# One stage for heads and experts: each pair's outputs normalised at once, projection begun early

## Chip, core and metric

The kernel runs on one core of one Trainium2 chip. The metric is the device time of one execution in microseconds. Three runs of the kernel before gave 927.82, 929.8 and 932.02 us; the median is 929.8. The profiled execution took 926.06 us, of which the profile's span covers 924.2.

## What is computed

A block of three layers on x, (2, 512, 512) in float32, with residual additions:

1. Cross attention of the 1024 normalised rows over a context of 2 x 8192 keys with a mask.
2. Causal self attention with 16 heads of 32 (latent projections of 128), its output projection `W_o` (512 x 512), and the addition to x:

```
attn = softmax(where(causal, Q K^T / sqrt(32), -inf))
x = x + (attn V).reshape(B, S, 512) @ W_o
```

3. A mixture of 16 experts on the normalised rows xn. Logits are cosine similarities less a sigmoid of the gates; rows without a positive logit take their two best experts; the weights w are a softmax over the active experts. Then

```
q, k, v = sum over e of w[n, e] * (xn @ proj[e])      # each (512, 128) per batch
o = softmax(q k^T / sqrt(128)) v
x = x + sum over e of w[n, e] * (o @ o_proj[e])
```

Float32 products are formed from a rounded high part and a low part: a product is three matmuls (high x high, low x high, high x low).

## The kernel before

The kernel is one program with one instruction stream per engine, put together in blocks; between blocks all engines meet. `cross_attention` is the first block, then `latents_heads`, `experts` and `expert_attention`. The order of the work is the order in which each engine's code is written out; semaphores (`wait_ge`, `then_inc`) tie the engines together.

**Heads (`latents_heads`, from L777).** Rows are kept in NT = 8 tiles of 128. The sixteen heads run through a pipeline over k = 0 ... 17. In step k TensorE forms, for head k + 2, eight row matmuls (`row`, L992, 128 to 512 columns wide, two PSUM banks in turn) whose row maxima VectorE takes with the causal mask (`row_max`, L1229). The maxima are turned (`turn_max`, L999), copied as a high and a low row, and taken by GpSimd's DMA queue into the head's key tile (`max_rows`, L879). For head k TensorE forms the scores, already less the maximum, in six units (`unit`, L1010 and L1013), which ScalarE exponentiates (`probs`, L1135). For a pair of heads and one side b (batch) it forms the values (`value`, L1033): 64 partitions of a PSUM bank hold the outputs of the two heads, the other 64 the sums of the exponentials, repeated 32 times per head; s = 2 pair + b counts these, and bank s % 2 is used. Row matmul n waits until maximum n - 2 is read.

ScalarE then copies the outputs into `oT` (L1143) and the sums into `hb` (L1146). GpSimd's queue collects one row of `hb` per head into `sums` (`sums`, L913), a tile of 128 x 128 that holds all sums of all heads. The outputs stay without normalisation.

**Experts (`experts`, from L1264).** VectorE takes the reciprocal of `sums` (L1405), splits it, and TensorE spreads it over the tile with constant matrices (`spread_inv`, L1526). VectorE multiplies the outputs with it (`scaled`, L1417), ScalarE and VectorE form the high and the low part (L1367, L1422), TensorE projects (`output`, L1537, 12 matmuls of 512 columns per tile), VectorE adds to x and takes the statistics (`add`), ScalarE the root, VectorE normalises (`normed`, L1439), TensorE turns (`turn`, L1547) and ScalarE and VectorE split again (`norm_hi`, L1379; `norm_lo`, L1444); `logits` (L1554, L1556) follow. The order on TensorE is output(t), turn(t - 2), logits(t - 3). Then a loop over eight rounds of two experts: U = 16 units (L1592), each 12 matmuls of 384 columns, whose results VectorE accumulates into `y` with the expert's weight (L1515). The gate weights are worked out on VectorE from the logits (L1466 to L1508) while the first units run. Expert weights are loaded by SyncE's queue (L1331) and split by GpSimd (L1353 to L1358).

Of the kernel before, what the change touches and what calls it, by code (L numbers as in the profile page):

```python
# [13 lines left out]
P = 128  # L14
# [765 lines left out]
def latents_heads(nc, T, io):  # L780
# [9 lines left out]
    LOADS = 3 * 16  # L790

# [7 lines left out]
    with ExitStack() as ctx:  # L799
        m = Mem(nc, ctx)  # L800
        ps, x, ident, acc = T["ps"], T["x"], T["ident"], T["acc"]
        v = m.sb("v", [P, NT, D])
        xnT = v[:].rearrange("p t d -> p (t d)").rearrange("p (c r) -> p c r", c=DC)
        qkT = m.sb("head_qkT", [P, 4, DC, B * S], F32R)
        with ExitStack() as first:
            f = Mem(nc, first)
            aThi, aTlo = f.sb("accT_hi", [P, 2, DC, P], F32R), f.sb("accT_lo", [P, 2, DC, P], F32R)
        qk3 = [m.sb(f"qk3_{j}", [3 * DK + 2, 2, B * S], F32R) for j in range(HC)]
        with ExitStack() as first:
            whi2 = Mem(nc, first).sb("W_qk_hi", [P, 2, D], F32R)  # L810
        hb = m.sb("head_sum_rows", [P, 2, S])
        whi, wlo = [whi2[:, 0], whi2[:, 1], m.sb("W_v_hi", [P, D], F32R)[:]], [T["latent_lo"][:, 2 + n] for n in range(3)]
        tri, closed_r, ident_r = m.sb("tri", [P, S]), m.sb("closed", [P, P], F32R), m.sb("ident_twice", [P, 2, P], F32R)
        rmax, same = m.sb("head_max", [P, 2, NT]), m.sb("same", [P, HC * NT])
        wraw = acc[:, NT // 2:NT]
        oT = acc[:].rearrange("p t d -> p (t d)").rearrange("p (c r) -> p c r", c=DC)
# [3 lines left out]
        primed = m.sb("exp_primed", [P, 1])  # L820

        with ExitStack() as first:
            f = Mem(nc, first)
            lhi, llo = f.sb("lat_hi", [P, 2, B * S], F32R), f.sb("lat_lo", [P, 2, B * S], F32R)
            xn = f.sb("xn2", [P, XRING, D])
        pT = [m.sb(f"head_probsT{i}", [P, B, 1280])[:] for i in range(RING - 1)]
        pT.append(T["latent"][:].rearrange("p a d -> p (a d)").rearrange("p (b n) -> p b n", b=B))
        mrow = [[m.sb(f"max_row_{h}{j}", [NT, P], F32R) for h in ("hi", "lo")] for j in range(2)]
# [11 lines left out]
        ones_set, sums_in = m.sem("k_ones_set"), [m.sem("sums_in0"), m.sem("sums_in1")]  # L840
# [9 lines left out]

        def side(half):
            return slice(half * S, half * S + S)

        with nc.Block() as block:

            @block.sync
            def _(sp):
# [11 lines left out]
                for h in range(NH):  # L869
                    load(h)  # L870
# [725 lines left out]

# [279 lines left out]
```

## Time and profile before

| | us | remark |
|---|---|---|
| median of three runs | 929.8 | 927.82 to 932.02 |
| profiled execution | 926.06 | span 924.2 |
| TensorE busy | 863.8 | 93% of the span |
| VectorE busy | 466.7 | 50% |
| ScalarE busy | 244.7 | 26% |
| GpSimd busy | 274.0 | 30% |

PE is TensorE's matmuls, PEld its weight loads (they overlap), DVE is VectorE, ACT ScalarE, POOL GpSimd. A busy share is an average over stages with different limits. A line such as `[1.43 <-DVE head_max L1229]` means that the engine stood idle for 1.43 us before this instruction, until VectorE had written `head_max` at line 1229. PEclk is the granted clock of TensorE, 1.00 being 2.4 GHz and 0.50 being 1.2 GHz.

### The profile page before, as it was taken

The page shows a single profiled execution, that of the slowest core. Times are in us where ns is not written, and L with a number is a line of the kernel's source. Part 1 is how long each engine was busy: PE and PEld are TensorE (multiplying, and loading weights), DVE is VectorE, ACT ScalarE, POOL GpSimd, SP SyncE. Part 2 cuts the span into 40 slices and gives each one's busy share as a digit, 9 for nine tenths or more (in the row PEclk, how much of TensorE's full clock was granted, in tenths as well). Part 3 has the DMA queues.
Part 4 walks back from the last instruction along what each step waited for, and adds up shares of the span by engine and source line. Part 5 has one row for each costly group of instructions (what it writes and reads, how often), then busy time and mean ns, then how long its engine had stood idle before and what let it go on. Part 6 is the DMA issues. An engine that isn't in the chain of part 4 may idle for free. (4 is left out here: it accounts for less than half of the span.)

```text
span 924.2 us, 13449 instructions
## 1 busy us (share of the span) xinstructions
PE 863.8 (93%) x4723; PEld 722.0 (78%) x4723; DVE 466.7 (50%) x1021; ACT 244.7 (26%) x518; POOL 274.0 (30%) x240
## 2 busy tenths in 40 slices
PE   6888999999998997999939799999999999899997
PEld 5667888888877665555527699999999999877885
DVE  5845444444445566566328772222222222357777
ACT  4333232332332464566613400000000000043221
POOL 0019632223203201223222214253352442012333
PEclk9999999999999999999969889999999999999999
DMA  8223211111100154555131101212113110000001
GB/s 338 83 103 103 80 36 46 57 45 57 45 0 1 46 113 94 105 105 117 25 89 52 28 19 57 79 45 80 56 45 91 45 45 0 0 1 1 24 23 46
DMA packets 48713, 56.09 MB, mean 61 GB/s; under 512 B 4761, under 2 KB 33313, under 8 KB 48161
## 3 DMA queue, kind: packets, MB, share of 16 engines
q1 hardware_dynamic: 46624, 55.37, 20.7%
q0 software_dynamic: 2048, 0.20, 0.2%
q8 instruction: 23, 0.38, 0.2%
q14 instruction: 18, 0.14, 0.0%
HBM read 40.68 MB, written 2.10 MB: 46 GB/s over the span
## 5 line engine op out<-in xcount | busy, mean ns | idle before, releaser
L1515 DVE SCALAR_TENSOR_TENSOR acc<-ps,w,acc 128x384 f32<-128x384 f32 x128 | 78.6, 618 | 181.1 <-PE ps L1592 180.6
L1592 PE MATMUL ps<-expert_hi,xn3T_hi 128*128 128x384 f32 x256 | 87.6, 342 | 0.0
L1592 PE MATMUL ps<-expert_hi,xn3T_lo 128*128 128x384 f32 x256 | 87.4, 341 | 0.0
L1592 PE MATMUL ps<-expert_lo,xn3T_hi 128*128 128x384 f32 x256 | 87.4, 341 | 0.0
L1592 PE MATMUL ps<-Wv_hi,xn3T_hi 128*128 128x384 f32 x256 | 85.6, 334 | 0.0
L1592 PE MATMUL ps<-Wv_hi,xn3T_lo 128*128 128x384 f32 x256 | 85.6, 334 | 0.0
L1592 PE MATMUL ps<-Wv_lo,xn3T_hi 128*128 128x384 f32 x256 | 85.6, 334 | 0.0
L1229 DVE CUSTOM_DVE_ANT_0 ps<-ps,tri 128x128 f32<-128x128 f32 (+3 forms) x128 | 62.0, 508 | 37.2 <-PE ps L992 36.9
L1806 DVE SCALAR_TENSOR_TENSOR x<-ps,w,x 128x512 f32<-128x512 f32 x96 | 68.3, 750 | 19.5 <-PE ps L1711 19.5
L1721 ACT COPY qkT<-ps 128x512 f32<-128x512 f32 x4 | 2.2, 594 | 261.6 <-PE ps L1662 261.6
L539 ACT ACTIVATE probs<-probs,shift 128x512 f32<-128x512 f32 x32 | 23.2, 724 | 143.0 <-DVE shift L728 143.0
L992 PE MATMUL ps<-qk 96*128 96x128 f32 (+3 forms) x128 | 48.4, 385 | 11.2 <-DVE head_max L1229 7.6
L434 PE MATMUL ps<-ctx_hi,probsT_hi 128*128 128x512 f32 x128 | 53.2, 416 | 3.7 <-issue 2.9
L1711 PE MATMUL ps<-O_hi,y_outT_hi 128*128 128x512 f32 x128 | 53.5, 418 | 2.0 <-ACT aside L1749 0.8
L413 PE MATMUL ps<-ctxT_hi,g_hi 128*128 128x512 f32 x128 | 50.6, 396 | 1.6 <-DVE ctxT_lo L714 1.6
L724 DVE CUSTOM_DVE_ANT_0 probs<-ps,mask_bias 128x512 f32<-128x512 f32 x32 | 22.1, 691 | 57.6 <-PE ps L413 57.6
L434 PE MATMUL ps<-ctx_lo,probsT_hi 128*128 128x512 f32 x128 | 51.1, 399 | 0.0
L413 PE MATMUL ps<-ctxT_hi,g_lo 128*128 128x512 f32 x128 | 51.0, 398 | 0.0
L434 PE MATMUL ps<-ctx_hi,probsT_lo 128*128 128x512 f32 x128 | 50.8, 397 | 0.0
L1711 PE MATMUL ps<-O_lo,y_outT_hi 128*128 128x512 f32 x128 | 50.5, 395 | 0.0
L1711 PE MATMUL ps<-O_hi,y_outT_lo 128*128 128x512 f32 x128 | 50.4, 394 | 0.0
L413 PE MATMUL ps<-ctxT_lo,g_hi 128*128 128x512 f32 x128 | 50.3, 393 | 0.0
(322 smaller groups left out, 2087.9 us busy)
## 6 DMA issues: line engine op xcount, KB each, us to landing
qk<-head_qkT SPq DMA_DIRECT2D x48, 256.0 KB, 4.5
ctx_raw<-in_ctx_dram SPq DMA_DIRECT2D x10, 1024.0 KB, 5.4
expert_raw<-in_qp_dram SPq DMA_DIRECT2D x16, 256.0 KB, 3.0
expert_raw<-in_kp_dram SPq DMA_DIRECT2D x16, 256.0 KB, 3.4
expert_raw<-in_vp_dram SPq DMA_DIRECT2D x16, 256.0 KB, 4.0
expert_out_raw<-in_op_dram SPq DMA_DIRECT2D x16, 256.0 KB, 4.5
x<-in_x_dram SPq DMA_DIRECT2D x2, 1024.0 KB, 11.1
mask_rows_a<-in_mask_dram SPq DMA_DIRECT2D x2, 1024.0 KB, 13.6
```

What stands on the lines that cost most here:

```text
L413: ins = pe.matmul(ps[:, SCORE + u % 2], a[:, d, tile(u)], b[:, s, d], start=n == 0, stop=n == 3 * DC - 1)
L434: ins = pe.matmul(ps[:, PV + u % 2], a[:, u % 2, k * P:(k + 1) * P], b[:, s, k], start=n == 0, stop=n == 3 * KC - 1)
L539: act.activation(p[:, u % 2], p[:, u % 2], ACT.Exp, bias=shift[:, u, bass.ds(r, 1)], scale=1.0, accum_out=rsum[:, u, bass.ds(r, 1)]).then_ ...
L724: dve.tensor_tensor_reduce(out=p[:, u % 2], in0=ps[:, SCORE + u % 2], in1=bias[:, u % QT], scale=1.0, scalar=LOWEST, op0=ALU.add, op1=ALU.max,
L992: pe.matmul(ps[:, ROW + t % 2, 0:(q + 1) * P], qk3[j][0:3 * DK, 0, t * P:(t + 1) * P], qk3[j][0:3 * DK, 1, b * S:b * S + (q + 1) * P], sta ...
L1229: dve.tensor_tensor_reduce(out=ps[:, ROW + t % 2, 0:n], in0=ps[:, ROW + t % 2, 0:n], in1=tri[:, S - n:S], scale=1.0, scalar=LOWEST, op0=AL ...
L1515: dve.scalar_tensor_tensor(out=y[:, t], in0=ps[:, (t + 4) % 8, 0:Q3], scalar=w[:, t, bass.ds(r * 2 + (j - 2), 1)], in1=y[:, t], op0=ALU.mu ...
L1592: ins = pe.matmul(ps[:, (t + 4) % 8, 0:Q3], a[:, d, tile(t)], b[j][:, d], start=i == 0, stop=i == 3 * DC - 1)
L1711: ins = pe.matmul(ps[:, UNIT + n % 3], a[:, t], b[:, e], start=i == 0, stop=i == 2)
L1721: act.copy(qkT[:, which, b * S:(b + 1) * S], ps[:, UNIT + which]).then_inc(qk_copied, 1)
L1806: dve.scalar_tensor_tensor(out=x[:, t], in0=ps[:, UNIT + n % 3], scalar=w[:, t, e:e + 1], in1=x[:, t], op0=ALU.mult, op1=ALU.add).then_inc ...
```

## The change

`latents_heads` and `experts` become one function and one block, `attention_and_experts`.

- The collection of the sums, the tile `sums`, the constant matrices `place` and the spreading are gone. For each s, VectorE takes the reciprocal of the 64 partitions of sums from PSUM straight into `hb`, at the partitions of the outputs (`invert`). For s = 0 ... 11 it stands in VectorE's queue behind `row_max(h, 5)` of head h = s + 4; the last four come behind the last maximum. ScalarE copies the outputs only.
- GpSimd multiplies the outputs, and forms the high and the low part (`normalise`), one s at a time, in step k = s + 3 behind max_rows(k).
- The projection waits per chunk of 128 channels for the pairs that it needs (`o_split`). It begins with the first three chunks of tiles 0 and 1.
- Its low and high outputs, and the turned rows of the third layer, lie in the tile that held Q and K of all heads; the expert weights' second raw tile lies over the latent weights, and there is one raw tile for the output weights where there were two. The expert weights' loads begin when the last values are through.
- On TensorE the first units of the first expert are put between the last turns and logits. The first round of the loop is written out. The first accumulation writes `y` instead of adding to zeros, and the memset goes. The column norms, the sigmoid and the function tables of ScalarE are prepared earlier.

The core of the diff:

```diff
+                sp.wait_ge(pv_ready, NS)
+                qkv = [io[n].rearrange("e (c p) h -> e p c h", p=P) for n in ("qp", "kp", "vp")]
+                with sp.Fori(1, E // 2 + 1) as r:
+                    for j in range(2):
+                        e = r * 2 + (j - 2)
+                        sp.wait_ge(split[j], r * 4)
+                        apart(sp, T["waited"])
+                        for n in range(3):
+                            sp.dma_start(raw[j][:, :, n], qkv[n][e]).then_inc(raw_in[j], 16)
+                        sp.wait_ge(split[1 - j], r * 4 + 4 * j)
+                        apart(sp, T["waited"])
+                        sp.dma_start(oraw[:], io["op"][e]).then_inc(raw_in[j], 16)
...
-                def sums(pair, b):
-                    s = pair * B + b
-                    pool.wait_ge(l_copied, s + 1)
-                    for i in range(2):
-                        h = 2 * pair + i
-                        row = (2 - 2 * (pair % 2) + i) * DK
-                        at = h * NT + b * QT
-                        pool.dma_start(T["sums"][at:at + QT], hb[row:row + 1, s % 2]).then_inc(sums_in[s % 2], 16)
+                def normalise(s):
+                    pair, b = divmod(s, B)
+                    c, at = pair // 2, slice(2 * (pair % 2) * DK, (2 * (pair % 2) + 2) * DK)
+                    pool.wait_ge(o_copied, s + 1)
+                    pool.wait_ge(l_inverted, s + 1)
+                    if s >= 1:
+                        pool.wait_ge(o_split, s)
+                    link(pool.tensor_tensor(oT[at, c, side(b)], oT[at, c, side(b)], hb[at, s % 2], ALU.mult))
+                    link(pool.tensor_copy(oThi[at, c, side(b)], oT[at, c, side(b)]))
+                    pool.tensor_tensor(oTlo[at, c, side(b)], oT[at, c, side(b)], oThi[at, c, side(b)].bitcast(F32),
+                                       ALU.subtract).then_inc(o_split, 1)
 
                 max_rows(0)
                 for k in range(1, NH + 3):
                     if k < NH:
                         max_rows(k)
                     if k >= 3:
-                        sums((k - 3) // B, (k - 3) % B)
-                for half in sums_in:
-                    pool.wait_ge(half, 16 * NH * B // 2)
+                        normalise(k - 3)
+                pool.wait_ge(o_split, NS)
...
                             pe.wait_ge(o_copied, s - 1)
-                            pe.wait_ge(l_copied, s - 1)
+                            pe.wait_ge(l_inverted, s - 1)
...
+                def output(t, chunks):
+                    o, wo = (oThi, oTlo), (T["Wohi"], T["Wolo"])
+                    if 0 in chunks and t >= 2:
+                        pe.wait_ge(x2_ready, t - 1)
+                    for d in chunks:
+                        pe.wait_ge(o_split, 4 * d + 3 + t // QT)
+                        for k, (a, b) in enumerate(halves):
+                            ins = pe.matmul(ps[:, OUT + t % 2], o[a][:, d, tile(t)], wo[b][:, d], start=d == 0 and k == 0,
+                                            stop=d == DC - 1 and k == 2)
+                    if DC - 1 in chunks:
+                        ins.then_inc(out_ready, 1)
...
+                pe.wait_ge(simsq_ready, 1)
+                pe.wait_ge(max_lo, NH)
+                for d in range(DC):
+                    ins = pe.matmul(ps[:, COLSQ, 0:E], T["ones"][:], simsq[:, d], start=d == 0, stop=d == DC - 1)
+                ins.then_inc(colsq_ready, 1)
+                pe.wait_ge(wo_split, 1)
+                output(0, range(DC - 1))
+                output(1, range(DC - 1))
+                output(0, (DC - 1,))
+                output(1, (DC - 1,))
+                pe.wait_ge(sim_split, 2)
+                pe.wait_ge(p_ready, NH * NU)
+                for t in range(2, NT):
+                    output(t, range(DC))
+                    turn(t - 2)
+                    if t >= 3:
+                        logits(t - 3)
+                pe.wait_ge(colsq_copied, 2)
+                logits(NT - 3)
+                expert(1, 0)
+                turn(NT - 2)
+                expert(1, 1)
+                turn(NT - 1)
+                logits(NT - 2)
+                expert(1, 2)
+                logits(NT - 1).then_inc(logits_ready, 1)
+                pe.wait_ge(x2_ready, NT)
+                pe.wait_ge(lo_ready, NT)
+                for n in range(3, U):
+                    if n == NT - 1:
+                        pe.wait_ge(logits_read, 1)
+                    expert(1, n)
+                with pe.Fori(2, E // 2 + 1) as r:
+                    for n in range(U):
+                        expert(r, n)
...
-                def output(pair, b):
-                    s = pair * B + b
-                    v0, l0 = 2 * (pair % 2) * DK, (2 - 2 * (pair % 2)) * DK
+                def output(s):
+                    pair, b = divmod(s, B)
+                    v0 = 2 * (pair % 2) * DK
                     act.wait_ge(pv_ready, s + 1)
                     if s == 0:
                         act.wait_ge(wo_split, 1)
                     act.copy(oT[v0:v0 + 2 * DK, pair // 2, side(b)], ps[v0:v0 + 2 * DK, PV + s % 2]).then_inc(o_copied, 1)
-                    if s >= 2:
-                        act.wait_ge(sums_in[s % 2], 32 * (s // 2))
-                    act.copy(hb[l0:l0 + 2 * DK, s % 2], ps[l0:l0 + 2 * DK, PV + s % 2]).then_inc(l_copied, 1)
...
+                def invert(s):
+                    pair, b = divmod(s, B)
+                    v0, l0 = 2 * (pair % 2) * DK, (2 - 2 * (pair % 2)) * DK
+                    dve.wait_ge(pv_ready, s + 1)
+                    if s >= 2:
+                        dve.wait_ge(o_split, s - 1)
+                    dve.reciprocal(hb[v0:v0 + 2 * DK, s % 2], ps[l0:l0 + 2 * DK, PV + s % 2]).then_inc(l_inverted, 1)
+
                 for h in range(2, NH):
                     row_max(h, 0)
                     row_max(h, 1)
                     max_low(h - 1)
                     for t in range(2, NT):
                         row_max(h, t)
+                        if t == 5 and h >= 4:
+                            invert(h - 4)
                 max_low(NH - 1)
+                for s in range(NH - 4, NH):
+                    invert(s)
```

## Rows read from the trace of the kernel before

**Rows 1.** Windows of five stretches: us, busy time (instructions) by engine, clock, DMA

```profile
402.70:409.80 7.10, 6.62 (x59) 4.17 (x55) 4.33 (x18) 4.21 (x10) 2.03 (x5) 1.00 0.54 111
465.40:479.50 14.10, 0.04 (x5) 0.01 (x1) 3.29 (x8) 1.16 (x2) 2.15 (x6) 0.59 0.12 25
479.50:532.20 52.70, 46.36 (x217) 38.22 (x217) 41.79 (x73) 19.45 (x45) 15.07 (x11) 0.86 0.25 71
532.20:551.00 18.80, 18.80 (x97) 18.80 (x98) 14.38 (x43) 0.31 (x1) 0.00 (x0) 0.89 0.03 10
550.80:803.00 252.20, 252.20 (x1443) 252.08 (x1441) 74.17 (x120) 0.00 (x0) 95.46 (x56) 1.00 0.17 50
```

**Rows 2.** Timeline of VectorE in one head: start, us, instruction, idle before

```profile
406.42 0.43 DVE L1229 CUSTOM_DVE_ANT_0 ps<-ps,tri 128x256 f32<-128x256 f32 x1 [0.86 <-PE ps L992]
406.89 0.57 DVE L1229 CUSTOM_DVE_ANT_0 ps<-ps,tri 128x384 f32<-128x384 f32 x1
```

**Rows 3.** Timeline of TensorE in the same head

```profile
407.66 0.30 PE L992 MATMUL ps<-qk 96*128 96x128 f32 x1
408.31 0.38 PE L992 MATMUL ps<-qk 96*128 96x256 f32 x1 [0.36 <-DVE head_max L1229]
```

**Rows 4.** VectorE's instruction groups by form, 470 to 545: busy us, mean ns

```profile
L1405 DVE RECIPROCAL sums_inv<-head_sums 128x128 f32<-128x128 f32 x1 | 0.9, 895 | 0.0
L1413 DVE TENSOR_TENSOR sums_inv_lo<-sums_inv_chunked,sums_inv_hi 128x512 fp32r<-128x512 f32 x1 | 0.7, 693 | 0.0
...
L1477 DVE TENSOR_TENSOR logits<-logits,inv_n 128x128 f32<-128x128 f32 x1 | 0.3, 293 | 0.0
...
L1472 DVE RECIPROCAL sig<-egate 128x16 f32<-128x16 f32 x1 | 0.3, 253 | 0.0
```

**Rows 5.** Timeline of TensorE: the turn of the maxima, four of sixteen

```profile
363.94 0.27 PE L999 MATMUL ps<-ident,head_max 128*8 128x128 f32 x1
...
372.88 0.28 PE L999 MATMUL ps<-ident,head_max 128*8 128x128 f32 x1
...
408.54 0.27 PE L999 MATMUL ps<-ident,head_max 128*8 128x128 f32 x1
...
451.16 0.27 PE L999 MATMUL ps<-ident,head_max 128*8 128x128 f32 x1 [0.50 <-DVE head_max L1229]
```

**Rows 6.** Timeline of ScalarE: the last two copies of outputs

```profile
463.35 0.58 ACT L1143 COPY acc<-ps 64x512 f32<-64x512 f32 x1 [0.52 <-PE ps L1033]
...
465.50 0.58 ACT L1143 COPY acc<-ps 64x512 f32<-64x512 f32 x1 [0.97 <-PE ps L1033]
```

**Rows 7.** GpSimd's instruction groups by form, 480 to 560

```profile
L1358 POOL TENSOR_TENSOR O_lo<-expert_out_raw,O_hi 128x512 f32 x3 | 3.9, 1285 | 0.5 <-POOL O_hi L1356 0.5
L1355 POOL TENSOR_TENSOR Wv_lo<-expert_raw,Wv_hi 128x1536 fp32r<-128x1536 f32 x1 | 3.4, 3416 | 0.1
...
L1356 POOL CAST O_hi<-expert_out_raw 128x512 f32 x3 | 2.5, 830 | 0.0
```

**Rows 8.** Timeline of TensorE behind two of its gaps

```profile
81.81 0.47 PE L434 MATMUL ps<-ctx_hi,probsT_hi 128*128 128x512 f32 x1 [2.93 <-issue]
...
525.61 0.86 PE L1547 MATMUL ps<-ident,xn 128*128 128x128 f32 x4 [4.27 <-DVE xn L1439]
```

**Rows 9.** Windows of three stretches, columns as in rows 1

```profile
82.20:85.60 3.40, 3.40 (x10) 2.63 (x9) 1.83 (x6) 2.44 (x6) 3.24 (x3) 0.50 0.91 266
...
365.50:368.90 3.40, 3.40 (x19) 1.31 (x12) 0.24 (x3) 0.21 (x1) 0.78 (x2) 0.50 0.61 118
...
526.00:536.20 10.20, 10.20 (x44) 10.06 (x43) 7.88 (x17) 3.89 (x10) 1.30 (x2) 0.50 0.36 104
```

**Rows 10.** Window of one projected tile, TensorE's L1537 alone

```profile
489.66:492.38 2.72, 2.72 (x12) 2.06 (x11) 1.00 0.00 0
```

**Rows 11.** Timeline of VectorE: one normalising

```profile
522.08 3.48 DVE L1439 TENSOR_SCALAR xn<-x,mv,rstd 128x512 f32<-128x512 f32 x1
```

More of the change, by code:

```diff
@@ new lines, in attention_and_experts @@
+        with ExitStack() as in_heads:
+            hb = Mem(nc, in_heads).sb("head_sum_rows", [P, 2, S])
+        whi = [m.sb("expert_hi", [P, DC, Q3], F32R)[:], T["Wohi"][:, :, 0:Q3]]
+        lhi_w, llo_w = [whi2[:, 0], whi2[:, 1], whiv[:]], [T["latent_lo"][:, 2 + n] for n in range(3)]
+        with ExitStack() as in_heads:
+            g = Mem(nc, in_heads)
+            tri, closed_r, ident_r = g.sb("tri", [P, S]), g.sb("closed", [P, P], F32R), g.sb("ident_twice", [P, 2, P], F32R)
+            rmax = g.sb("head_max", [P, 2, NT])
@@ L972, in group @@
                     for k, (a, b) in enumerate(halves):
-                        ins = pe.matmul(ps[:, GBANK[n]], w[a][which][:, c * P:(c + 1) * P], l[b][:, which, side(half)],
+                        ins = pe.matmul(ps[:, GBANK[n]], wl[a][which][:, c * P:(c + 1) * P], l[b][:, which, side(half)],
                                         start=k == 0, stop=k == 2)
@@ new lines, in turn, with logits @@
+                def turn(t):
+                    pe.wait_ge(xn3_ready, t + 1)
+                    if t >= 2:
+                        pe.wait_ge(lo_ready, t - 1)
+                    for d in range(DC):
+                        ins = pe.transpose(ps[:, X3_TURN + t % 2, d * P:(d + 1) * P], xn3[:, t, d * P:(d + 1) * P], ident[:])
+                    ins.then_inc(turned, 1)
+                def logits(t):
+                    pe.wait_ge(lo_ready, t + 1)
+                    for d in range(DC):
+                        pe.matmul(ps[:, LOGITS, 2 * t * E:2 * (t + 1) * E], xnhi[:, d, tile(t)],
+                                  simh[:, d].rearrange("p a e -> p (a e)"), start=d == 0, stop=False)
+                        ins = pe.matmul(ps[:, LOGITS, 2 * t * E:(2 * t + 1) * E], xnlo[:, d, tile(t)], simh[:, d, 0],
+                                        start=False, stop=d == DC - 1)
+                    return ins
@@ new lines, in expert @@
+                def expert(r, n):
+                    j, t = divmod(n, NT)
+                    if t == 0:
+                        pe.wait_ge(split[j], r * 4 + 2)
+                    pe.wait_ge(y_added, r * U + (n + 1 - NT))
+                    i = 0
+                    for d in range(DC):
+                        for a, b in ((xnhi, whi), (xnlo, whi), (xnhi, wlo)):
+                            ins = pe.matmul(ps[:, (Y + t) % 8, 0:Q3], a[:, d, tile(t)], b[j][:, d], start=i == 0,
+                                            stop=i == 3 * DC - 1)
+                            i += 1
+                    ins.then_inc(y_ready, 1)
@@ L1469, in _ @@
[L1469 to L1472 removed]
+                link(dve.tensor_scalar(norm_n, norm_n, 1e-12, None, ALU.max))
+                link(dve.reciprocal(inv_n, norm_n))
+                link(dve.tensor_scalar(norm_e, norm_e, 1e-12, None, ALU.max))
+                link(dve.reciprocal(inv_e, norm_e))
```

537 lines of the change are left out of this document (198 added, 339 removed).

## The prediction

> **What bounds the kernel now.** I read the page first for the shares: TensorE is busy for 93% of the span, so whatever moves the end has to move TensorE. Then I cut the span into stages with the windows view [rows 1]. In a steady head (402.7 to 409.8) TensorE is busy for 6.62 of 7.10 us and VectorE for 4.33: TensorE is nearly the bound, and VectorE has 2.8 us free, but scattered. Between 465.4 and 479.5 TensorE does nothing for 14.1 us: this is the end of one stage, the collection of the sums and the start of the next. From 479.5 to 532.2 it is busy for 46.36 of 52.7, at a mean clock of 0.86. From 532.2 it streams the experts without a gap, up to 803.0. The timeline of VectorE and TensorE in one head [rows 2, 3] then shows who waits: row_max 5 of the next head (256 wide) starts at 406.42, row_max 6 at 406.89, and TensorE's next row matmuls at 407.66 and 408.31 follow, the second after 0.36 us of waiting for head_max. A row matmul may run only two ahead of the maxima, as there are two banks for them. So this piece of VectorE's queue is on the path of the heads now, with about 0.1 us to spare at most, while its free time lies elsewhere (ahead of the 512-wide row 3 and of row 5).
>
> The change touches two places: it puts work into each head, and it takes away the gap and part of the stage behind it. I price both.
>
> **The reciprocals in the heads.** Each (pair, side) gets a reciprocal of 64x512 on VectorE, placed behind row_max(h, 5). For its price there are two reciprocals of more than a few elements [rows 4]: 128x128 takes 895 ns and 128x16 takes 253. The slope is (895 - 253) / 112 = 5.73 ns an element, so 512 elements take 895 + 384 x 5.73 = 3,095 ns: 3.1 us. Fewer partitions do not help, as the instruction goes by elements per partition. The bounds: an ordinary pass, (693 - 293) / 384 = 1.04 ns an element [rows 4], would make it 0.69 us, if a source in PSUM or the length changed everything; and nothing in the trace is dearer than 5.73 plus the fixed part. I take 3.1, because both rows are of this very operation.
>
> The Trainium skill (VectorE: DVE Perf Modes, First, the fixed hardware budget) says that the reciprocal is an iterative divide with a repeat count of 8. Eight passes of 1.04 ns would be 8.3 ns an element and 4.4 us here, estimated from that page; the row shows 5.73 ns, so 5.5 passes. The sum by it would be 12 x 1.3 = 15.6 us worse than by the row.
>
> How much of 3.1 us is on the path? All of it. The values of this pair are through (their last matmul lies before row matmul 5), so the reciprocal starts as row_max 5 ends, at 406.9 in the head shown. Row_max 6, until now at 406.89, starts at 410.0, TensorE's row 0 of the next head at 410.8 instead of 407.66 and row 1 at 411.4 instead of 408.31. What TensorE can do in between (row matmuls 6 and 7, the last unit) is issued by 407.7. After row 1 it has its 6.6 us of work as before. The head is 7.1 + 3.1 = 10.2 us long. The steady length is (451.16 - 408.54) / 6 = 7.10 [rows 5]. Reciprocals stand behind row_max 5 of heads 4 to 15, that is 12: 12 x 3.1 = 37.2 us. The other four come behind the last maxima and are counted below.
>
> Beside it, ScalarE loses a 64x512 copy per pair (0.58 us, like the ones at 463.35 and 465.50 [rows 6]); it is idle for 2.9 of the 7.10 us, so that is worth nothing. GpSimd loses the two issues of sums and gets three operations on 64x512; the 128x512 ones take 1.29 (subtract) and 0.83 (cast) [rows 7], so with the multiply 1.29 + 0.83 + 1.29 and short waits: 3.5 us, and up to 1 us less if 64 lanes were to count. With two issues of max rows it is 4.6 of 10.2 us. In its queue normalise(k - 3) stands ahead of max_rows(k + 1); the reciprocal is done as head k begins, GpSimd at 3.5 us into it, and the maxima are wanted some 10 us later. That hides. Without this cover it would be up to 3.5 us a head. The kernel's other new waits (o_split on VectorE, l_inverted on TensorE) refer to two pairs back and are met.
>
> **The clock in the heads.** TensorE then stands still for 3.1 us in every head, and after one row matmul of 128 columns for 0.6 more. The trace has only few such gaps: 2.93 us ahead of 81.81, and 4.27 ahead of 525.61 [rows 8]; both are followed by a granted clock of 0.50, for 82.2 to 85.6 and for 526.0 to 536.2 [rows 9]. A drop inside a head is there once: 365.5 to 368.9 at 0.50 [rows 9], and this head takes 372.88 - 363.94 = 8.94 us instead of 7.10 [rows 5]: 1.8 us. So each head may cost between 0 and 1.8 us more, 0 to 22 us in all. I take two heads in three, 8 drops, at 1.6 (a part of the slow stretch falls on idle time): 12.8 us.
>
> **The end of the heads and the projection.** All times here are those of the kernel before, as if the heads had not been lengthened. The last two pairs' values end at 463.3 and 465.4 (ScalarE's copies at 463.35 and 465.50 follow them [rows 6]), those before about 455.4 and 460.2. The four last reciprocals run 455.4 to 458.5, 460.2 to 463.3, 463.4 to 466.5 and 466.5 to 469.6. GpSimd at 3.5 us each ends 13 at 466.8, 14 at 470.3 and 15 at 473.8. TensorE meanwhile does the column squares (0.9 us at full clock) and three chunks of outputs 0 and 1. One output of 12 matmuls takes 2.72 us [rows 10], so 18 take 4.1: it reaches the last chunk at 470.4, as normalise 14 ends, and has both outputs at 471.8. Gone are the 14.1 us gap, the sixteen spreading matmuls and the scaling per tile.
>
> Then a tile costs TensorE 2.72 + 0.6 (turn) + 0.9 (logits) = 4.2 us, and VectorE, without scaling and the low half, 3.3 us (add 0.7, statistics 1.1, normalising 0.7, low half 0.7): TensorE bounds it. Laid out step by step, with 1 us of waiting for the first normalised tile, output 7 ends at 495.9 and the turn and logits behind it at 497.4. Logits 5 wait for VectorE until 499.2. With units 0, 1 and 2 of the first expert between the last turns and logits the logits are done at 509.6, and five more units of 2.10 us (252.2 us for 120 units, the last of rows 1) end at 520.2. Today the eight units of the first expert end at 551.0 [rows 1]. That is 30.8 us, if nothing collides.
>
> Two things do. GpSimd splits the first expert at 473.8 and the second once output 7 is done, and its subtraction of 128x1536 takes 3.4 us [rows 7]; VectorE's normalising that meets it takes 3.48 us [rows 11], where it is held until GpSimd is through, which is the 4.27 us gap of TensorE in [rows 8] too. The second collision stays in the new order: 3 us of waiting ahead of logits 5, and again a drop of the clock, 1.2 more, as dense units now follow. The first is new in this place, and costs between nothing and 4 us, depending on who gets there first: I take 2. So 30.8 - 6.2 = 24.6 us gained; both collisions at their full price with longer slow stretches leave 20.
>
> The gates: from the logits to the weights VectorE needs about 9.3 us, and the first accumulation 0.6; the ninth unit needs it after five units, 10.5 us. That is hidden with 0.6 us to spare; were VectorE blocked there, up to 1 us is lost. The memset of the accumulator (2.6 us) and the waits for norms were hidden before and gain nothing. From the second round on everything is as before, to the end.
>
> **The sum** against the profiled execution, 926.06 us (span 924.2): + 37.2 + 12.8 - 24.6 = + 25.4, so 951.5. The median of the runs, 929.8, lies 3.7 above this execution: 955.
>
> **Rivals.**
> A, the forecast: the reciprocals bound the heads, and the clock falls in most of them. 955 us; chance 0.50.
> B, the same without the clock: 929.8 + 37.2 - 24.6 = 942. For it: waits of 1.3 to 1.6 us in the trace mostly passed without a drop. Against it: both gaps of about 3 us and more had one. 0.20.
> C, the clock falls in each of 12 heads at 1.8, and the collisions take their full price: 929.8 + 37.2 + 21.7 - 20 = 969. 0.12.
> D, the other side: a long reciprocal out of PSUM is no dearer than an ordinary pass. Then 12 x 0.69 = 8.3 us go into the heads, no gap is long enough for the clock, and 24.6 come back: 913.5. It decides at 24.6 / 12 = 2.05 us: below it the change wins. Against it speaks the 895 ns of the 128x128 [rows 4]. 0.10. A price close to 2.05 would mean no change: 0.03.
> E, eight passes: 4.4 us each, 955 + 15.6 = 971. 0.05. The page named above would have it so; the row speaks against it.
>
> **The range.** A alone spans 946 to 964. To hold eight in ten it takes in B and most of C: 936 to 968. I count 0.5% (4.6 us) as what a measurement can tell from no change. Faster 0.10, same 0.03, slower 0.87.
>
> **What would show it.** Right: a VectorE RECIPROCAL of 64x512 sixteen times near 3.1 us; turns of the maxima 10 to 12 us apart instead of 7.1; TensorE waiting about 3 us per head for head_max; a granted clock of 0.50 in most heads; output matmuls directly behind the last values. It is wrong if the reciprocals take under 2 us, if the distance of the heads grows by less than the reciprocal (then VectorE's free time did take it in), if the clock stays at 1.00 in the heads, or if the time between the last value and the end of the first expert's eight units, 85.6 us now, is not near 61.

## The result, and the profile after

The changed kernel takes 975.47 us (median of four runs, 973.95 to 979.69), the kernel before, in runs taken beside it, 928.81 us. The ratio is 1.0517 with a 95% interval of 1.049 to 1.0544: slower by 46.7 us. The forecast was 955 us with a range of 936 to 968. The direction was right, the time lies 7.5 us above the range.

The profiled execution of the changed kernel took 979.69 us, that of before 926.06: 53.6 us more. The medians differ by 46.7, so about 7 us of these 53.6 belong to the two executions that were profiled and not to the change. I cut both at the same four events, so that every part is a difference of two timeline times ("the last value matmul" is the last of the heads' value matmuls):

| stretch | before | after | difference |
|---|---|---|---|
| start to the fourth turn of the maxima | 363.94 | 367.00 | +3.1 |
| fourth turn to the last (12 heads) | 87.22 | 153.95 | +66.7 |
| last turn to the end of the last value matmul | 14.26 | 17.80 | +3.5 |
| from there to the second expert's first matmul | 85.59 | 66.27 | -19.3 |
| all that follows | | | -0.4 |

The turns are those of [rows 5]. What became long shows in the page's groups (line, operation, count, busy and mean; behind the bar the idle time of the engine ahead of them and its releaser):

```profile
L1087 PE MATMUL ps<-qk 96*128 96x128 f32 (+3 forms) x128 | 58.6, 466 | 43.1 <-DVE head_max L1429 40.2
...
L1461 DVE RECIPROCAL head_sum_rows<-ps 64x512 f32<-64x512 f32 x16 | 53.7, 3355 | 8.1 <-PE ps L1128 7.6
```

A reciprocal of 64x512 takes 3,355 ns, and TensorE stands for 43.1 us ahead of row matmuls. VectorE's timeline in one head shows the reciprocal where the prediction had put it, between the maxima of 256 and of 384 columns, which stood back to back in [rows 2]:

```profile
413.08 0.43 DVE L1429 CUSTOM_DVE_ANT_0 ps<-ps,tri 128x256 f32<-128x256 f32 x1 [1.09 <-PE ps L1087]
...
413.60 3.35 DVE L1461 RECIPROCAL head_sum_rows<-ps 64x512 f32<-64x512 f32 x1
416.88 0.53 DVE L1429 CUSTOM_DVE_ANT_0 ps<-ps,tri 128x384 f32<-128x384 f32 x1
```

TensorE's timeline of the same head: the turns L1094 are 13.38 us apart, where they were 7.1 [rows 5], and where [rows 3] had one wait of 0.36 there are now two, 3.18 and 0.28:

```profile
405.24 0.42 PE L1094 MATMUL ps<-ident,head_max 128*8 128x128 f32 x1
...
417.66 0.30 PE L1087 MATMUL ps<-qk 96*128 96x128 f32 x1 [3.18 <-DVE head_max L1429]
418.24 0.58 PE L1087 MATMUL ps<-qk 96*128 96x256 f32 x1 [0.28 <-DVE head_max L1429]
418.62 0.41 PE L1094 MATMUL ps<-ident,head_max 128*8 128x128 f32 x1
```

A wait of 3.5 us does not make 13 out of 7. The windows of the changed kernel (busy and count of each engine, then the granted clock, columns as in [rows 1]) show the rest:

```profile
353.00:370.00 17.00, 16.47 (x61) 13.68 (x65) 11.18 (x43) 8.21 (x17) 3.09 (x6) 0.51 0.36 75
376.80:383.80 7.00, 5.42 (x24) 2.62 (x24) 3.69 (x12) 1.36 (x3) 4.16 (x5) 0.53 0.46 95
383.80:390.50 6.70, 3.97 (x35) 2.57 (x31) 4.95 (x8) 2.42 (x5) 0.00 (x0) 0.98 0.19 42
...
418.20:421.70 3.50, 3.46 (x15) 2.12 (x19) 1.66 (x7) 1.35 (x3) 3.06 (x5) 0.51 0.38 80
...
520.95:538.75 17.80, 17.36 (x158) 8.85 (x158) 9.46 (x4) 8.96 (x18) 8.38 (x11) 0.82 0.01 1
538.75:605.02 66.27, 57.38 (x298) 51.47 (x297) 44.55 (x95) 14.74 (x39) 21.11 (x15) 0.87 0.22 60
```

In most heads one stretch of about 7 us runs near the half clock (0.53) and the next at 0.98. The single drop inside a head of before [rows 9] was read as 3.4 us long; these are twice as long. Two of the heads have a low stretch of only about 3.5 us (from 418.2, shown, and from 482.9), and these are the two with periods of 12.0 us; all periods (distances of two turns) from the fourth turn on are 12.0 to 13.6 us. The first line is the stretch ahead of the fourth turn, at 0.51 before any reciprocal has run (the first starts at 374.11). This stretch also differs between executions of identical code: the fourth turn is at 367.00 here, at 363.89 and 368.36 in two experiments that have the same code up to there. So I don't count its 3.1 us as shown to come from the change.

Behind the last value matmul the gap of 14.1 us of [rows 1] is gone: the waits of TensorE over 0.6 us up to the second expert are now

```profile
546.14 0.70 PE L1199 MATMUL ps<-Wv_hi,head_qkT 128*128 128x512 f32 x2 [0.71 <-DVE x L1477]
552.38 1.11 PE L1209 MATMUL ps<-ident,acc 128*128 128x128 f32 x4 [3.22 <-DVE acc L1486]
581.13 0.37 PE L1216 MATMUL ps<-sim_halves,head_qkT 128*128 128x32 f32 x1 [4.96 <-DVE head_qkT L1491]
```

The two long ones are the collisions of the prediction. VectorE's normalising, 0.55 us elsewhere, takes as long as GpSimd's subtraction beside it (first VectorE's timeline, then GpSimd's):

```profile
548.86 3.47 DVE L1486 TENSOR_SCALAR acc<-x,mv,rstd 128x512 f32<-128x512 f32 x1
...
576.91 3.48 DVE L1486 TENSOR_SCALAR acc<-x,mv,rstd 128x512 f32<-128x512 f32 x1
```

```profile
548.62 3.43 POOL L1011 TENSOR_TENSOR expert_lo<-expert_raw,expert_hi 128x1536 fp32r<-128x1536 f32 x1
...
576.68 3.42 POOL L1011 TENSOR_TENSOR Wv_lo<-expert_raw,Wv_hi 128x1536 fp32r<-128x1536 f32 x1
```

### The profile page after: what moved, and what is told of

It reads as the page before. It is cut to its first block and busy times, and to the rows that moved or that the text cites. A ratio compares the mean times of both kernels' runs of the same rounds, so it can differ in the third digit from the quotient of the medians.

```text
span 977.9 us, 13374 instructions
## 1 busy us (share of the span) xinstructions
PE 893.6 (91%) x4707; PEld 736.2 (75%) x4707; DVE 505.8 (52%) x1012; ACT 233.8 (24%) x496; POOL 305.6 (31%) x251
## 5 line engine op out<-in xcount | busy, mean ns | idle before, releaser
L1230 PE MATMUL ps<-expert_hi,head_qkT 128*128 128x384 f32 x512 | 132.1, 339 | 0.0
L1230 PE MATMUL ps<-Wv_hi,head_qkT 128*128 128x384 f32 x512 | 131.5, 338 | 0.0
L1087 PE MATMUL ps<-qk 96*128 96x128 f32 (+3 forms) x128 | 58.6, 466 | 43.1 <-DVE head_max L1429 40.2
L1230 PEld LDWEIGHTS ps<-expert_hi,head_qkT 128*128 128x128 f32 x512 | 93.9, 191 | 0.0
L1230 PEld LDWEIGHTS ps<-Wv_hi,head_qkT 128*128 128x128 f32 x512 | 93.1, 188 | 0.0
L1230 PE MATMUL ps<-Wv_lo,head_qkT 128*128 128x384 f32 x256 | 86.5, 338 | 0.0
L1230 PE MATMUL ps<-expert_lo,head_qkT 128*128 128x384 f32 x256 | 86.5, 338 | 0.0
L1087 PEld LDWEIGHTS ps<-qk 96*128 96x128 f32 x128 | 30.4, 238 | 70.8 <-issue 53.6
L1461 DVE RECIPROCAL head_sum_rows<-ps 64x512 f32<-64x512 f32 x16 | 53.7, 3355 | 8.1 <-PE ps L1128 7.6
L1128 PE MATMUL ps<-head_probsT,v 128*32 128x512 f32 (+3 forms) x176 | 57.3, 587 | 0.0
L1128 PE MATMUL ps<-head_probsT,ones 128*32 128x512 f32 (+3 forms) x176 | 57.3, 587 | 0.0
## 6 DMA issues: line engine op xcount, KB each, us to landing
mask_rows_a<-in_mask_dram SPq DMA_DIRECT2D x2, 1024.0 KB, 14.1
```

Of the source, the lines that this page charges most:

```text
L1087: pe.matmul(ps[:, ROW + t % 2, 0:(q + 1) * P], qk3[j][0:3 * DK, 0, t * P:(t + 1) * P], qk3[j][0:3 * DK, 1, b * S:b * S + (q + 1) * P], sta ...
L1128: ins = pe.matmul(ps[quarter * DK:(quarter + 1) * DK, PV + s % 2, kt * P:S], lhsT, pT[h % RING][:, b, at:at + wide], start=kt == 0, stop=k ...
L1230: ins = pe.matmul(ps[:, (Y + t) % 8, 0:Q3], a[:, d, tile(t)], b[j][:, d], start=i == 0, stop=i == 3 * DC - 1)
L1461: dve.reciprocal(hb[v0:v0 + 2 * DK, s % 2], ps[l0:l0 + 2 * DK, PV + s % 2]).then_inc(l_inverted, 1)
```

## The experiments

Periods below are distances of the turns of the maxima in the profiled execution; "12 heads" is fourth turn to last, "the transition" the end of the last value matmul to the second expert's first matmul. In the changed kernel they are 153.95 and 66.27 us, before 87.22 and 85.59. All ratios are to the kernel before, run beside each experiment.

**The heads' part alone.** The kernel before, with sixteen reciprocals of 64x512 that nothing but a reuse of the buffer waits for, in the same place of VectorE's queue, one head later:

```diff
                         row_max(h, t)
+                        if t == 5 and h >= 5:
+                            invert(h - 5)   # dve.reciprocal(hb[v0:v0 + 64, s % 2], hb[l0:l0 + 64, s % 2])
```

> The kernel before with one thing added: sixteen reciprocals of 64x512 from the copied sums in SBUF (results unused), behind row_max 5 of heads 5 to 15, the last five behind the last maximum. Theory (this alone makes the heads long): 11 heads of about 12.8 us instead of 7.1, so 929 + 11 x 5.7 = 992 us and up to 10 us more where the last five delay the next stage's start. Rival (the heads are long because of the change's GpSimd work or its waits): heads under 8 us, below 945 us. It also gives the price of this reciprocal from SBUF, 3.1 to 3.4 us.

Measured: 991.65 us, ratio 1.0687 (1.0657 to 1.0717), so +63.2 us against 928.49 beside it. The periods are 10.6 to 13.4 us, mostly near 12.9, with the same wait of TensorE:

```profile
409.34 0.30 PE L992 MATMUL ps<-qk 96*128 96x128 f32 x1 [3.18 <-DVE head_max L1230]
```

So the lengthened heads follow from one instruction in this place; the other parts of the change are not needed for them. By the medians the rest of the change brings about 63.2 - 46.7 = 16.5 us back; about, because here eleven reciprocals stand in the heads and in the changed kernel twelve. The source does not matter either: from SBUF the reciprocal takes 3,343 ns, from PSUM 3,355.

**A copy in its place.** The output is then multiplied with the sums instead of their inverses.

```diff
-                    dve.reciprocal(hb[v0:v0 + 2 * DK, s % 2], ps[l0:l0 + 2 * DK, PV + s % 2])
+                    dve.tensor_copy(hb[v0:v0 + 2 * DK, s % 2], ps[l0:l0 + 2 * DK, PV + s % 2])
```

> The changed kernel with an ordinary copy of 64x512 in the place of each of the sixteen reciprocals, same waits, same place in VectorE's queue (so the outputs are multiplied by the sums instead of divided). Theory (the length of the reciprocal sits on the path of every head and its gap pulls the clock down): the copy takes 0.6 to 0.7 us, a head 7.8 us instead of 12.8, the clock stays at 1.00 in the heads; 12 x 5.0 = 60 us and some 3 at their end are saved, so about 912 us. Rival 1 (the clock falls in the heads for another reason, GpSimd's work or the merged stage): heads of about 10 us, about 943 us. Rival 2 (something else in the merged stage lengthens the heads, not the reciprocal): above 960.

Measured: 921.83 us, ratio 0.9933 (0.9912 to 0.9954), nearest to the theory but 10 us above it, because the clock does not stay. The page has the copy at 688 ns:

```profile
L1461 DVE COPY head_sum_rows<-ps 64x512 f32<-64x512 f32 x16 | 11.0, 688 | 13.4 <-PE ps L1128 13.0
```

This is rival D's price, 0.69 us, and yet not its time, 913.5. The windows of two heads in a row say why: the first, 9.34 us long, has a clock of 0.82, the second, 7.80 us, of 1.00.

```profile
390.67:400.01 9.34, 8.41 (x57) 4.58 (x56) 5.00 (x18) 3.89 (x8) 4.17 (x5) 0.82 0.42 87
400.01:407.81 7.80, 6.82 (x56) 4.17 (x55) 5.00 (x19) 3.70 (x8) 4.29 (x6) 1.00 0.51 105
```

Between the fifth turn and the last, 5 of 11 periods are of the long kind, though TensorE waits only like this in a head:

```profile
399.21 0.30 PE L1087 MATMUL ps<-qk 96*128 96x128 f32 x1 [0.53 <-DVE head_max L1429]
399.79 0.38 PE L1087 MATMUL ps<-qk 96*128 96x256 f32 x1 [0.28 <-DVE head_max L1429]
```

Even a division as cheap as a copy would win 7 us in this place, and not the 16 of rival D. The reciprocal instead of the copy, with all that hangs on it, costs 975.5 - 921.8 = 54 us. What decides why one head drops and the next does not stays open.

**The wait filled.** The changed kernel with TensorE kept at work while it waits; the results of the added matmuls are not used.

```diff
+                    if 3 <= k < NH - 1:
+                        for i in range(26):
+                            pe.matmul(ps[:, TURN, 256:512], closed_r[:], ident_r[:]...)   # 256 columns
                     rows(0, 1)
```

> The changed kernel with 26 extra matmuls of 256 columns (results unused) ahead of row matmul 0 in steps 3 to 14, where TensorE waits for VectorE's reciprocal. They take some 2.8 us at full clock, inside the gap of 3.2 us. Theory (the gap costs 3.5 us a head by itself and the half clock behind it 2.2 more): the clock stays at 1.00 in the heads, a head takes 10.6 us instead of 12.8, so 975 - 12 x 2.2 = 949 us. Rival (the clock is not what makes the rest of the heads longer): heads stay at 12.8 us or grow by the extra work, 975 us or more.

Measured: 943.25 us, ratio 1.0165 (1.0134 to 1.0196), 32 us faster than the changed kernel by doing more. Two heads:

```profile
406.52:416.99 10.47, 9.90 (x82) 7.27 (x81) 7.66 (x19) 3.70 (x8) 4.24 (x6) 1.00 0.37 78
416.99:427.46 10.47, 9.94 (x82) 7.29 (x81) 7.69 (x19) 3.67 (x8) 4.17 (x6) 1.00 0.37 77
```

The period is 10.4 us at a clock of 1.00. The 12 heads take 126.78 us. This splits the 66.7 us: 126.78 - 87.22 = 39.6 belong to the reciprocals, 153.95 - 126.78 = 27.2 to the clock. The first of the twelve periods takes no part in the second term: it is 12.28 us filled and 12.20 unfilled, and the stretch of 0.50 at its start is there before the first reciprocal. So the 27.2 us fall on the eleven heads behind it, 2.5 us each. Behind the last turn the value matmuls take 14.92 instead of 17.80: 2.9 more from the clock.

**The reciprocal ahead of the 512-wide maximum**, where the prediction had seen VectorE free:

```diff
                     for t in range(2, NT):
+                        if t == 3 and h >= 5:
+                            invert(h - 5)
                         row_max(h, t)
-                        if t == 5 and h >= 4:
-                            invert(h - 4)
```

> The changed kernel with each reciprocal moved in VectorE's queue from behind row_max 5 of head s + 4 to ahead of row_max 3 of head s + 5, where VectorE was idle for 1.7 us and row matmuls 4 and 5 have slack. Nothing else changes. Theory (place and not price decides; VectorE's idle pieces of 2.8 us take most of the 3.36 us): a head takes 8.0 us, no gap of TensorE is over 1.3 us, the clock stays; 12 x 4.8 = 58 us saved, about 918 us, faster than both kernels. Rival (3.36 us are on the path wherever they stand): heads above 10.5 us and a falling clock, about 975 us.

A miss: 965.74 us (958.05 to 966.74), ratio 1.0384 (1.0333 to 1.0436). The wait for `head_max` is down to 0.37, but another has come, for the DMA of the max rows (TensorE's timeline, then GpSimd's):

```profile
435.66 0.39 PE L1087 MATMUL ps<-qk 96*128 96x256 f32 x1 [0.37 <-DVE head_max L1429]
...
439.71 0.79 PE L1105 MATMUL ps<-qk 98*128 98x512 f32 x1 [3.56 <-DMA qk<-max_row_lo]
```

```profile
432.63 1.27 POOL L987 TENSOR_TENSOR acc<-acc,head_sum_rows 64x512 f32<-64x512 f32 x1 [7.95 <-issue]
...
434.65 1.27 POOL L989 TENSOR_TENSOR head_qkT<-acc,head_qkT 64x512 fp32r<-64x512 f32 x1
435.87 0.57 POOL L950 DMA_DIRECT2D qk<-max_row_hi  x1
```

The ten waits of this kind between the fourth turn and the last are 0.6 to 3.9 us long, 26.1 us together; the next expectation calls them 2.4 to 3.6 us per head, which is too narrow. GpSimd issues the max rows only at 435.87, directly behind normalise(k - 3), which waited for the later reciprocal. The prediction had called exactly this cover, and priced its loss at up to 3.5 us a head; the experiment overlooked it.

**The same with normalise(k - 4)**, so that one more issue of max rows stands ahead of it:

```diff
-                for k in range(1, NH + 3):
+                for k in range(1, NH + 4):
                     if k < NH:
                         max_rows(k)
-                    if k >= 3:
-                        normalise(k - 3)
+                    if k >= 4:
+                        normalise(k - 4)
```

> The kernel of the run before with the reciprocals moved (e3_moved, 966 us), and in GpSimd's queue each normalisation one step later, behind the max rows of the next head (normalise(k - 4) in step k). In e3_moved TensorE waited 2.4 to 3.6 us per head for the DMA of the max rows, which stood behind a normalisation that waited for the moved reciprocal. Theory (the place is right, GpSimd's queue took the gain back): these waits go, a head takes 8.0 to 8.1 us at full clock, and where the clock falls, as in half of the heads with the short copy, 9.6; from the third turn to the last 97 to 107 us instead of 139, so 924 to 935 us. Rival (VectorE's idle pieces cannot be used, 3.36 us are on the path anywhere): heads of 10.5 us and more, 955 us or above.

Measured: 920.4 us (919.67 to 924.41), ratio 0.9921 (0.9893 to 0.9948): faster than both kernels, and more so than the expectation. All work of the changed kernel is in it. The 12 heads take 101.03 us. Two windows and the two waits of a head:

```profile
372.80:381.10 8.30, 6.78 (x56) 4.22 (x57) 7.76 (x19) 3.78 (x8) 4.11 (x5) 1.00 0.46 96
...
389.30:398.00 8.70, 8.22 (x56) 4.88 (x57) 7.77 (x19) 3.89 (x8) 4.17 (x6) 0.80 0.45 94
```

```profile
386.81 0.39 PE L1087 MATMUL ps<-qk 96*128 96x256 f32 x1 [1.04 <-DVE head_max L1429]
...
389.12 0.39 PE L1087 MATMUL ps<-qk 96*128 96x256 f32 x1 [0.36 <-DVE head_max L1429]
```

VectorE is busy for 7.76 of 8.3 us: with the reciprocal, 4.3 + 3.36 = 7.7 us of work do not fit into the 7.1 us of before. Wherever the reciprocal stands, a head can't be shorter than these 7.7 us. What moving it saves is the waiting at the wrong end of its queue, 3.18 to 1.04 us, and with it most of the half clock.

**The reciprocal in halves.** The same version, with two instructions of 64x256, ahead of the maxima 3 and 5:

```diff
-                        if t == 3 and h >= 5:
-                            invert(h - 5)
+                        if t in (3, 5) and h >= 5:
+                            invert(h - 5, t // 5)   # columns 256 * c to 256 * c + 256
```

> The version with the reciprocal moved ahead of row_max 3 and normalise one head later (920.4 us), its 64x512 reciprocal cut into two of 64x256, one ahead of row_max 3 and one ahead of row_max 5. There VectorE is busy for 7.7 of 8.23 us in a head and TensorE waits 1.04 us ahead of row matmul 5. Theory: only the length of the one instruction makes that wait; halves of about 1.7 us leave VectorE as the bound, a head of 7.9 us, 11 x 0.3 = 3.5 us less, and fewer drops of the clock (one head in two is 0.5 us longer now): 914 to 917 us. Rival: the second half makes a wait of the same length ahead of row matmul 7: 920 us, as without the cut. Second rival: two instructions cost clearly more than one (over 0.5 us a head): 924 us.

Measured: 927.83 us (922.7 to 929.77), ratio 0.9971 (0.9953 to 0.9989), slower than with the reciprocal whole. None of the three had it. The halves cost 2 x 1,744 = 3,488 ns, only 133 more than the whole. The wait has moved, now ahead of a 512-wide row matmul and the next narrow one:

```profile
389.43 0.50 PE L1087 MATMUL ps<-qk 96*128 96x512 f32 x1 [1.21 <-DVE head_max L1429]
390.78 0.38 PE L1087 MATMUL ps<-qk 96*128 96x256 f32 x1 [0.42 <-DVE head_max L1429]
```

A head at full clock is 8.22 us as without the cut, but 7 of the 11 periods from the fifth turn on are 9.5 to 9.7 us long, where without the cut 4 of 11 are 8.7. That was the rival of an unchanged wait, with more loss by the clock than it allowed for.

**A small fill.** The moved version with five matmuls of 256 columns ahead of row matmul 5 in heads 3 to 13, where TensorE waits for 1.04 us.

> The version with the reciprocal moved and normalise one head later (920.4 us), with five extra matmuls of 256 columns (0.11 us each) ahead of row matmul 5 in heads 3 to 13, inside the 1.04 us in which TensorE waits there. Every second head has a clock of 0.80 and is 0.5 us longer (8.74 against 8.23). Theory: the wait, short as it is, is what costs the clock; filled, the clock stays at 1.00 and all heads are 8.2 us: 5 x 0.5 = 2.5 us less and up to 1 behind them, 917 us. Rival: the clock falls for other reasons (the narrow matmuls of a head): 920 us, drops as before. Above 924 us: the fill itself is on the path.

Measured: 919.33 us (916.16 to 921.91), ratio 0.99 (0.988 to 0.9921), not to be told from 0.9921 without the fill. The filled wait is down to 0.25 us, and there are fewer drops, 2 of 11 periods, but each costs 1.1 us instead of 0.5: the 11 periods sum to 92.2 us, as without it (92.1). One window of each kind:

```profile
408.57:416.80 8.23, 7.51 (x61) 4.82 (x60) 7.72 (x18) 3.78 (x8) 4.31 (x6) 1.00 0.46 99
425.03:434.36 9.33, 8.85 (x61) 5.17 (x60) 7.69 (x18) 4.00 (x8) 4.26 (x6) 0.82 0.42 87
```

In a head at full clock TensorE is now busy for 7.51 of 8.23 us, without the fill for 6.78 of 8.30, and drops still come. Filling the wait is therefore not enough here, unlike in the changed kernel; what else brings these drops is open.

**The inverse on ScalarE**, as exp(-ln(sum)); VectorE has no reciprocal in the heads at all, nothing is left out.

```diff
+                    act.activation(hb[v0:v0 + 2 * DK, s % 2], ps[l0:l0 + 2 * DK, PV + s % 2], ACT.Ln)
 ...
+                    act.activation(hb[v0:v0 + 2 * DK, s % 2], hb[v0:v0 + 2 * DK, s % 2], ACT.Exp, scale=-1.0)
```

> The changed kernel with the reciprocal taken off VectorE: ScalarE forms exp(-ln(sum)), a logarithm from PSUM (64x512) behind the copy of the outputs and an exponential in place behind unit 5, about 0.6 us each; nothing is left out. Theory (only the 3.36 us on VectorE's path made the heads long): heads of 7.1 to 7.2 us as before the change, at most one or two drops of the clock, and the gain of 19 us behind them stays: 905 to 912 us, faster than both. Rival 1 (ScalarE becomes the bound: 1.2 us more per head in front of the next probabilities): heads of 7.8 to 8.5 us, 917 to 930 us, with drops of the clock in some. Rival 2 (logarithm and exponential need different tables, loaded at 1.28 us twice a head): heads above 9 us, above 935.

Measured: 933.09 us, ratio 1.0044 (1.0029 to 1.006), between the rivals. The groups of ScalarE by form (of the load ahead of each ln and of the one back):

```profile
L1320 ACT ACT_TABLE_LOAD x16 | 20.5, 1283 | 0.3
...
L1309 ACT ACT_TABLE_LOAD x14 | 18.0, 1283 | 0.2
```

Each head pays two table loads, 2.57 us, beside 0.59 and 0.63 us of work, and ScalarE, busy for 3.8 us of a head in the moved version, is busy for 7.1 to 7.7. The 12 heads take 111.62 us and the last values 22.65 us instead of 17.80. The Trainium skill (ScalarE: Activation LUTs, Table sets: the hidden batching unit) says that ln and exp share one set and need one load between them. The trace does not agree for this kernel: the loads alternate, one ahead of each ln and one ahead of the exponential behind it.

**The normalisation of the third layer on ScalarE**, in the changed kernel, to take VectorE's long pass out of GpSimd's way:

```diff
-                    dve.tensor_scalar(xn3[:, t], x[:, t], mv[:, t, 0:1], rstd[:, t:t + 1], ALU.subtract, ALU.mult)
+                    dve.scalar_tensor_tensor(out=scale[:, t:t + 1], in0=mv[:, t, 0:1], scalar=-1.0, in1=rstd[:, t:t + 1], ...)
 ...
+                    act.activation(xn3[:, t], x[:, t], ACT.Identity, bias=scale[:, t:t + 1], scale=rstd[:, t:t + 1])
```

> The changed kernel, with the normalisation of the third layer's rows (128x512) on ScalarE instead of VectorE (scale and bias per row; one small VectorE instruction forms the bias). Theory (the two stalls of TensorE in the projection, 3.22 and 4.96 us, are VectorE held while GpSimd subtracts, each with a half clock behind it): both stalls go, from the last value to the second expert 57 us instead of 66.3, so 966 us. Rival (the stalls are the chain of add, statistics, root and normalisation itself, and ScalarE only takes its place with 0.6 us more per tile): 66 us or more, 975 or above.

Measured: 976.17 us, ratio 1.051 (1.0469 to 1.055), no gain. VectorE's timeline has the reason:

```profile
547.33 3.22 DVE L1492 SCALAR_TENSOR_TENSOR scale<-mv,rstd 128x1 f32<-128x1 f32 x1
...
574.85 3.21 DVE L1492 SCALAR_TENSOR_TENSOR scale<-mv,rstd 128x1 f32<-128x1 f32 x1
```

An instruction of one element per partition, 0.16 us elsewhere, takes 3.22 us: it starts 0.23 us behind GpSimd's subtraction (547.10, 3.43 us) and ends with it. TensorE still waits 3.79 and 4.70 us. So one element per partition is held as long as 512 are: the width of the pass does not make the hold. The Trainium skill (SBUF — State Buffer, Who interferes with whom) states that a VectorE instruction with two SBUF inputs contends with a GpSimd instruction that reads SBUF, and that one with at most one SBUF input, outside the fast modes, does not. Here the trace agrees: the new instruction reads `mv` and `rstd`, both in SBUF. An edit by that rule would have had to remove the second SBUF operand, which was not tried.

**Combinations.** The two ScalarE edits together:

> Both: the reciprocal as exp(-ln) on ScalarE, and the third layer's normalisation on ScalarE. If both theories hold the gains add, as they lie in different stages: 897 to 903 us, faster than the kernel before by 3%. If ScalarE binds in either stage, the time is that of the other one alone: 910 us or more.

Measured: 932.63 us (927.39 to 939.0), ratio 1.0037 (1.001 to 1.0064), as with the first alone. The moved version with ScalarE's normalising:

> The version with the reciprocal moved and normalise one head later (920.4 us), with the normalisation of the third layer's rows on ScalarE, so that no VectorE pass is held beside GpSimd's split of the expert. In the same edit on the changed kernel the stretch from the last turn of the maxima to the second expert shortened from 84.07 to 81.28 us in the profiled execution, though the medians were alike. Theory: 2 to 3 us less: 917.5 to 918.5 us. Rival: the wait is handed on to the next in line (the low half on VectorE) and nothing is gained in the median: 920 to 922 us.

Measured: 920.74 us, ratio 0.9919 (0.99 to 0.9938), as without it: the rival. Halves, a fill of three matmuls, normalise(k - 4) and ScalarE's normalising together:

> All of it: two half reciprocals, normalise one head later, three extra matmuls of 256 columns ahead of row matmul 5 in heads 3 to 13, the third layer's normalisation on ScalarE. If the gains add up (3.5, 2, 2.5): 912 to 914 us. If VectorE's sum of 7.7 us in a head is the bound whatever is done, 915 to 918. 920 or more would say that they stand in for one another or that the fill is in the way.

Measured: 925.09 us (921.95 to 927.77), ratio 0.9959 (0.9944 to 0.9974), the case "920 or more". It is most likely the halves' loss: seven of the eleven periods are 9.4 to 9.7 us again.

## Why the prediction was wrong, step by step

| step of the prediction | said | measured (profiled executions) |
|---|---|---|
| reciprocals on the path, 12 heads | +37.2 | +39.6 |
| clock in the heads | +12.8 | +27.2 |
| last turn to last value | in the transition | +3.5, 2.9 of it the clock |
| stretch ahead of the fourth turn | 0 | +3.1 |
| transition | -24.6 | -19.3 |

**The step that failed is the clock's.** Its mechanism was right: TensorE stands for 3 us and the clock falls. Its size was not. I had it fall in 8 of 12 heads at 1.6 us, 12.8 us in all; the filled version shows 27.2 us in all, twice that, from 11 heads at 2.5 us. The upper bound, 1.8 a head, came from the one drop inside a head of the kernel before, a low stretch of 3.4 us [rows 9] in a head whose longest wait, just ahead of it, was 1.31 us. Most low stretches of the changed kernel are near 7 us. A bound that rests on one drop in another surrounding was no bound, and the range, 936 to 968, leaned on it. The long drop was there to be read: the one behind the 4.27 us gap in [rows 9] lasts 10.2 us. The prediction also counted only two gaps of about 3 us and more. The trace of before has two others: 14.06 us ahead of 479.49, with a clock of 0.50 behind it, and 4.19 us ahead of 7.29, near the start, with 1.00 behind it.

**The reciprocal.** Price 3.1 forecast, 3.355 measured. The slope was taken between 16 and 128 elements, 5.73 ns; between 256 and 512 it is (3,355 - 1,744) / 256 = 6.29 ns. The rest of the step held: all of it on the path, TensorE waiting for `head_max` by 3.18 + 0.28 us, turns 10.4 us apart where the clock is kept (10.2 forecast). Rival E's eight passes, 8.3 ns, are not seen.

**The transition.** The gap went as said. Of the 5 us of waiting that the collisions were given, the two waits took 3.22 and 4.96: the first one came in full (2 assumed), the second was 2 longer than the 3 assumed. That is 3.2 of the 5.3 us that were missed. The rest is most likely the clock, 0.87 over this stretch; with the small fill, where both collisions also happen, it is 0.95 and the stretch 63.04 us. This is argued, not isolated. In the version with halves the first collision does not happen and the stretch is 61.43 us, near the 61 forecast. No run has the stretch without a collision, so the prediction's ideal, 85.6 - 30.8 = 54.8 us, is not shown; 61.43 less the wait of 5.60 that is left in that version gives 55.8, an estimate that agrees with it. The discount was too small.

**What was hidden.** GpSimd's three operations take 1.27 + 0.61 + 1.27 us and start after 7.6 to 9.1 us of idle time in the heads around 420; no gap of TensorE in the changed kernel goes back to them. The cover that the prediction named was real, as its loss in the moved version shows (0.6 to 3.9 us of waiting, a little more at the most than the 3.5 it was priced at). The ninth unit of the experts does not wait.

**The rivals.** A's mechanism stands, its time doesn't. C, 969, has the right mechanism, a clock loss in each head, with its 1.8 still too small; its 20 us for the stage behind the heads are close to the 19.3 measured. E, 971, has the nearest number, and by luck: its reciprocal of 4.4 us is not there, and the clock made up the difference. B falls: the clock was lost. D falls on the price, and the copy shows that even at 0.69 us the time would have been 922 and not 913.5, because its premise that no gap is long enough for the clock does not hold: five of eleven heads drop with waits of 0.5 and 0.3 us, and the 12 heads take 103.97 us, 8.5 more than 87.22 + 8.3.

## What to carry to other kernels

Price a new wait on TensorE twice: once as the wait, and once as the clock behind it, which here cost 2.5 us a head beside 3.5 us of waiting; take the length of the low stretch from the longest such row of the trace, not from one in a denser place. Ask of an instruction that is put into a full queue not only how long it is but what stands next behind it: with the reciprocal behind row_max 5 the whole change cost 46.7 us; with the same reciprocal ahead of row_max 3, and GpSimd's queue put in order as well, the kernel became 0.8% faster than before. The move alone kept most of the loss, 37 us.

## What was not expected of the hardware

- A low stretch of the clock was near 7 us long in most heads of the changed kernel (0.53 from 376.8 to 383.8), and 26 useless matmuls of 256 columns a head made the kernel 32 us faster by keeping the clock at 1.00.
- Waits of 0.53 and 0.28 us in a head were accompanied by drops in five of eleven heads, and a fill that brought one wait down to 0.25 did not end them. What decides there is open.
- An instruction of 128x1 on VectorE took 3.22 us beside GpSimd's 128x1536 subtraction.
- 64x512 operations on GpSimd take 1.27 us where 128x512 ones take 1.29: half the partitions saved nothing. The prediction had left up to 1 us open for that.
- A reciprocal costs the same from PSUM (3,355 ns) and from SBUF (3,343 ns), and 133 ns more when cut in two.
